# Pairing two batches per step in a two-layer graph network kernel

## The diff under test

A step of the loop now handles two batches, i and i+1. On TensorE the transposes of batches i-2 and i-1 stand together, and g of both is one product whose moving operand holds the transposed x1 of both batches, 512 columns instead of 256; ScalarE and VectorE round and subtract this g in two pieces of 512 columns, one for each half of g's rows and both batches. The transposes and g share a PSUM tile of two banks, ps_tg, in place of ps_x1T and ps_g. Tiles that live long have rings of four instead of three, the others (y, s, their squares and folds, g) rings of two. h is computed term by term over both halves. The order of operations on every engine is new in the loop, in the lead to it and in the end behind it, and loads and stores go out in pairs. The first pair step begins at batch 4, and g of batches 2 to 29 is computed in 14 pairs; batches 0, 1, 30 and 31 have a g product each.

```diff
-RING = 3
+RING = 4
...
-    LOOP_FIRST = 3 * RING
-    LOOP_END = (B - 2) // RING * RING
+    FIRST_PAIR = 4
+    LOOP_FIRST = 2 * RING
+    LOOP_END = (B - 4) // RING * RING
+    assert B % RING == 0
...
-        vg_h, vg_l = sb("vg_h", [P, C, 1 + RING, D], F32R), sb("vg_l", [P, C, 1 + RING, D], F32R)
+        vg_h, vg_l = sb("vg_h", [P, C, 1 + 2, D], F32R), sb("vg_l", [P, C, 1 + 2, D], F32R)
...
-        yT_h, yT_l = ring("yT_h", [P, C, N], F32R), ring("yT_l", [P, C, N], F32R)
+        yT_h, yT_l = two("yT_h", [P, C, N], F32R), two("yT_l", [P, C, N], F32R)
         r = ring("r", [P, T, D])
         x1 = ring("x1", [P, T, D])
-        x1T_h, x1T_l = ring("x1T_h", [P, C, N], F32R), ring("x1T_l", [P, C, N], F32R)
-        gT_h, gT_l = [vg_h[:, :, 1 + i] for i in range(RING)], [vg_l[:, :, 1 + i] for i in range(RING)]
+
+        x1T_all_h, x1T_all_l = sb("x1T_all_h", [P, C, RING, N], F32R), sb("x1T_all_l", [P, C, RING, N], F32R)
+        x1T_h, x1T_l = [x1T_all_h[:, :, i] for i in range(RING)], [x1T_all_l[:, :, i] for i in range(RING)]
+        gT_h, gT_l = [vg_h[:, :, 1 + i] for i in range(2)], [vg_l[:, :, 1 + i] for i in range(2)]
         v_h, v_l = ring("v_h", [P, T, D], F32R), ring("v_l", [P, T, D], F32R)
-        s = ring("s", [P, T, N])
-        s_h, s_l = ring("s_h", [P, T, N], F32R), ring("s_l", [P, T, N], F32R)
-        s_sq = ring("s_sq", [P, T, N])
-        fold = ring("fold", [P, N])
-        fold_h, fold_l = ring("fold_h", [P, N], F32R), ring("fold_l", [P, N], F32R)
-        ssq_diag = ring("ssq_diag", [P, T, P])
+        s = two("s", [P, T, N])
+        s_h, s_l = two("s_h", [P, T, N], F32R), two("s_l", [P, T, N], F32R)
+        s_sq = two("s_sq", [P, T, N])
+        fold = two("fold", [P, N])
+        fold_h, fold_l = two("fold_h", [P, N], F32R), two("fold_l", [P, N], F32R)
+        ssq_diag = two("ssq_diag", [P, T, P])
...
+        ps_y, ps_h, ps_ssq, ps_o = bank("ps_y"), bank("ps_h"), bank("ps_ssq"), bank("ps_o")
...
+        ps_tg = ctx.enter_context(nc.psum_tensor("ps_tg", [P, 2, 2, 256], F32))
...
+        def x1T_bank(b):
+            return ps_h[:] if b.last else ps_tg[:, b.side]
+
+        def g_bank(b):
+
+            return ps_ssq[:] if b.first else ps_tg[:, 1 - b.side]
...
+            def pair_step(at):
+                load_x(at(3))
+                if at(4):
+                    load_x(at(4))
+                store(at(-4))
+                store(at(-3))
...
-                product(ps_h, yT_h[b.slot], yT_l[b.slot], w_h, w_l,
-                        await_stat_lo=lambda: pe.wait_ge(yT_l_ready, b.b + 1)).then_inc(h_done, 1)
+                product_by_terms(ps_h, (yT_h[b.side], w_h, None), (yT_h[b.side], w_l, None),
+                                 (yT_l[b.side], w_h, lambda: pe.wait_ge(yT_l_ready, b.b + 1))).then_inc(h_done, 1)
 
             def x1_transpose(b):
-                if b.bank_reused:
-                    pe.wait_ge(x1T_l_ready, b.b)
+                if b.last:
+                    pe.wait_ge(r_ready, B)
+                    pe.wait_ge(last_x1_1_ready, 1)
+                elif b.fixed and b.b == 2:
+                    pe.wait_ge(gT_l_ready, 2)
+                elif not b.fixed or b.b > 2:
+                    pe.wait_ge(gT_l_ready, b.b - 1)
                 pe.wait_ge(x1_ready, b.b + 1)
-                if b.last:
-                    pe.wait_ge(last_x1_1_ready, 1)
-                transposed(ps_x1T, x1[b.slot]).then_inc(x1T_done, 1)
+                transposed(x1T_bank(b), x1[b.slot]).then_inc(x1T_done, 1)
 
             def g_product(b):
 
                 if b.first:
                     pe.wait_ge(a_l_ready, 1)
-                if b.bank_reused:
+                else:
+                    pe.wait_ge(x1T_l_ready, b.b)
                     pe.wait_ge(gT_l_ready, b.b)
                 pe.wait_ge(x1T_h_ready, b.b + 1)
-                product(ps_g, a_h, a_l, x1T_h[b.slot], x1T_l[b.slot],
+                product(g_bank(b), a_h, a_l, x1T_h[b.slot], x1T_l[b.slot],
                         await_mov_lo=lambda: pe.wait_ge(x1T_l_ready, b.b + 1)).then_inc(g_done, 1)
 
+            def g_pair(a):
+
+                pe.wait_ge(x1T_l_ready, a.b + 1)
+                pe.wait_ge(x1T_h_ready, a.b + 2)
+                both = slice(a.slot, a.slot + 2)
+                for j in range(2):
+                    cut = slice(j * P, (j + 1) * P)
+                    for c in range(2):
+                        nc.tensor.matmul(ps_tg[:, j], a_h[:, c, cut], x1T_all_h[:, c, both], start=(c == 0), stop=False)
+                    for c in range(2):
+                        nc.tensor.matmul(ps_tg[:, j], a_l[:, c, cut], x1T_all_h[:, c, both], start=False, stop=False)
+                    if j == 0:
+                        pe.wait_ge(x1T_l_ready, a.b + 2)
+                    for c in range(2):
+                        last = nc.tensor.matmul(ps_tg[:, j], a_h[:, c, cut], x1T_all_l[:, c, both], start=False, stop=(c == 1))
+                    last.then_inc(g_done, 1)
...
+            def pair_step(at):
+
+                sum_squares(at(-4))
+                x1_transpose(at(-2))
+                x1_transpose(at(-1))
+                h_product(at(0))
+                g_pair(at(-2))
+                o_product(at(-3))
+                y_product(at(1))
+                sum_squares(at(-3))
+                vr_product(at(-2))
+                h_product(at(1))
+                y_product(at(2))
+                o_product(at(-2))
+                vr_product(at(-1))
...
             g_product(batch(1))
-            x1_transpose(batch(2))
             h_product(batch(3))
             vr_product(batch(1))
-            sum_squares(batch(0))
+            y_product(batch(4))
             o_product(batch(0))
-            g_product(batch(2))
-            o_product(batch(1))
-            for i in range(4, LOOP_FIRST):
-                step(*(batch(i - lag) for lag in range(4)))
+            for i in range(FIRST_PAIR, LOOP_FIRST, 2):
+                pair_step(lambda d: batch(i + d))
             with pe.Fori(LOOP_FIRST // RING, LOOP_END // RING) as turn:
-                for k in range(RING):
-                    step(*(Batch(turn, k, lag) for lag in range(4)))
-            for i in range(LOOP_END, B):
-                step(*(batch(i - lag) for lag in range(4)))
+                for k in (0, 2):
+                    pair_step(lambda d: Batch(turn, k, -d))
+            for i in range(LOOP_END, B - 2, 2):
+                pair_step(lambda d: batch(i + d))
 
             last = batch(B - 1)
-
-            def between_halves():
-                x1_transpose(last)
-                sum_squares(batch(B - 3))
-            vr_product(batch(B - 2), between=between_halves)
+            sum_squares(batch(B - 6))
+            x1_transpose(batch(B - 4))
+            x1_transpose(batch(B - 3))
+            h_product(batch(B - 2))
+            g_pair(batch(B - 4))
+            o_product(batch(B - 5))
+            y_product(last)
+            sum_squares(batch(B - 5))
+            x1_transpose(batch(B - 2))
+            vr_product(batch(B - 4))
+            h_product(last)
+            g_product(batch(B - 2))
+            o_product(batch(B - 4))
+            vr_product(batch(B - 3), between=lambda: x1_transpose(last))
+            sum_squares(batch(B - 4))
             g_product(last)
-            pe.wait_ge(r_ready, B)
-            product(ps_h, x1T_h[last.slot], x1T_l[last.slot], wvT_h, wvT_l).then_inc(last_v_done, 1)
+            o_product(batch(B - 3))
+            vr_product(batch(B - 2))
+            sum_squares(batch(B - 3))
+            pe.wait_ge(r2_halves, 2 * (B - 3))
+            product(ps_o, x1T_h[last.slot], x1T_l[last.slot], wvT_h, wvT_l).then_inc(last_v_done, 1)
             pe.wait_ge(yT_l_ready, B)
             pe.wait_ge(gT_h_ready, B)
-            rel = x1T_h[last.slot], x1T_l[last.slot], gT_h[last.slot], gT_l[last.slot]
+            rel = x1T_h[last.slot], x1T_l[last.slot], gT_h[last.side], gT_l[last.side]
             product_half(0, ps_y, *rel, await_mov_lo=lambda: pe.wait_ge(gT_l_ready, B)).then_inc(last_rel_0_done, 1)
-            product_half(1, ps_g, *rel).then_inc(vr_done, 1)
+            product_half(1, ps_tg[:, 1], *rel).then_inc(vr_done, 1)
...
+            def g_pair_hi(a, j):
+                act.wait_ge(g_done, a.b + 1 + j)
+                act.wait_ge(vr_done, a.b)
+                nc.scalar.copy(vg_h[:, j, 1:3], ps_tg[:, j]).then_inc(gT_h_ready, 1)
...
+                x1T_hi(at(-2))
+                x1T_hi(at(-1))
+                row_norm(at(-4))
+                v_hi(at(-3))
+                s_hi(at(-3))
+                square(at(-3))
+                g_pair_hi(at(-2), 0)
+                g_pair_hi(at(-2), 1)
+                fold_hi(at(-3))
+                std_1(at(0))
+                layernorm_1(at(0))
+                y_hi(at(1))
+                row_norm(at(-3))
+                std_2(at(-4))
+                x_hi(at(3))
+                v_hi(at(-2))
+                s_hi(at(-2))
```

(222 more changed lines are left out.)

273 lines of the change are left out of this document (107 added, 166 removed).

## What the kernel has to compute

```python
def _layernorm(x, axis=-1, eps=1e-05):
    m = jnp.mean(x, axis=axis, keepdims=True)
    v = jnp.var(x, axis=axis, keepdims=True)
    return (x - m) / jnp.sqrt(v + eps)

# x: (32, 256, 256), adj: (256, 256), weight, Wq, Wk, Wv: (256, 256), all float32
def _L0_gnn_ref(x, adj, weight, bias):
    y = jnp.einsum('nm,bmd->bnd', adj, x)
    return jnp.einsum('bnd,do->bno', y, weight) + bias

def _L1_gnn_ref(x, adj, Wq, Wk, Wv):
    q = jnp.einsum('bnd,ed->bne', x, Wq)
    k = jnp.einsum('bnd,ed->bne', x, Wk)
    v = jnp.einsum('bnd,ed->bne', x, Wv)
    rel = adj.T[None, :, :] * jnp.einsum('bnd,bmd->bnm', q, k)
    rel = rel / jnp.linalg.norm(rel, axis=2, keepdims=True)
    return jnp.einsum('bnm,bmd->bnd', rel, v)

x = _layernorm(x + _L0_gnn_ref(x, adj, weight, bias))
x = _layernorm(x + _L1_gnn_ref(x, adj, Wq, Wk, Wv))
```

## The kernel as it stood

| | before |
|---|---|
| median of 3 runs | 311.97 us (311.27 to 313.16) |
| profiled execution: its own time | 312.35 us |
| profiled execution: span | 310.2 us |
| TensorE (PE) busy | 301.8 us, 97% |
| VectorE (DVE) busy | 255.9 us, 82% |
| ScalarE (ACT) busy | 190.4 us, 61% |
| GpSimd (POOL) busy | 198.7 us, 64% |
| share of PE in the chain that ended last | 89% |

### One profiled run, no edit

How to read it: one execution, slowest core, us unless ns; L and a number is a source line. 1 busy time by engine, 2 the same in 40 slices (tenths; PEclk the granted TensorE clock), 3 DMA queues, 4 the chain that set the end, 5 groups by cost and what they waited for, 6 DMA issues and landing times.

```text
span 310.2 us, 7343 instructions
## 1 busy us (share of the span) xinstructions
PE 301.8 (97%) x2172; PEld 283.5 (91%) x2172; DVE 255.9 (82%) x869; ACT 190.4 (61%) x422; POOL 198.7 (64%) x225
## 2 busy tenths in 40 slices
PE   7999999999999999999999999999999999999993
PEld 6899899999999999999999999999999999999892
DVE  2986688888888888888888888888888888888896
ACT  3466556665765665665666576566567566656561
POOL 2535566768666767776676867676776667686543
PEclk9999999999999999999999999999999999999998
DMA  6520002211022211012222011212101211200013
GB/s 194 162 69 3 0 1 70 68 69 41 31 68 70 70 68 52 26 57 68 68 68 67 35 33 68 68 68 68 45 34 57 68 68 68 68 34 2 35 61 110
DMA packets 10639, 18.41 MB, mean 59 GB/s; under 512 B 1152, under 2 KB 2304, under 8 KB 10624
## 3 DMA queue, kind: packets, MB, share of 16 engines
q1 hardware_dynamic: 10336, 17.96, 17.7%
q10 hardware_dynamic: 288, 0.26, 0.2%
HBM read 9.83 MB, written 8.39 MB: 59 GB/s over the span
## 4 chain that ended last, share of the span: by engine, by line
PE 89%; DVE 5%; ACT 3%; issue 2%; POOL 1%; DVEq 0%; POOLq 0%
PE ps_o L271 13%; PE ps_vr L326 9%; PE ps_vr L324 9%; PE ps_vr L330 9%; PE ps_h L249 5%; PE ps_h L257 5%; PE ps_h L253 5%; PE ps_g L253 5%; PE ps_g L257 5%; PE ps_g L249 5%; PE ps_y L253 4%; PE ps_x1T L279 4%; PE ps_y L249 4%; PE ps_y L257 4%; PE ps_ssq L349 1%
## 5 line engine op out<-in xcount | busy, mean ns | idle before, releaser
L974 POOL TENSOR_TENSOR s_l<-s,s_h 128x512 fp32r<-128x512 f32 x31 | 40.3, 1299 | 64.2 <-ACT s_h L546 64.2
L950 POOL TENSOR_TENSOR x_l<-x_in,x_h 128x512 fp32r<-128x512 f32 x30 | 38.7, 1290 | 19.0 <-ACT x_h L493 15.8
L513 ACT ACTIVATE x<-r,shift,rstd 128x256 f32<-128x256 f32 x63 | 34.5, 595 | 20.3 <-DVE shift L705 19.5
L522 ACT CAST x1T_h<-ps_x1T 128x512 fp32r<-128x512 f32 x32 | 18.8, 587 | 45.2 <-PE ps_x1T L279 45.2
L956 POOL TENSOR_TENSOR xb<-x_in,bias_in 128x512 f32<-128x512 f32 x32 | 41.7, 1305 | 4.4 <-DMA bias_in<-in_L_gnn_bias_dram 2.5
L324 PE MATMUL ps_vr<-vg_h,x1T_h 128*128 128x512 f32 x120 | 37.2, 391 | 0.0
L326 PE MATMUL ps_vr<-vg_h,x1T_l 128*128 128x512 f32 x120 | 37.2, 391 | 0.0
L330 PE MATMUL ps_vr<-vg_l,x1T_h 128*128 128x512 f32 x120 | 37.1, 390 | 0.0
L967 POOL TENSOR_SCALAR x<-r,rstd,shift 128x256 f32<-128x256 f32 x62 | 34.1, 561 | 1.8 <-DVE shift L780 1.7
L988 POOL TENSOR_TENSOR fold_l<-fold,fold_h 128x256 fp32r<-128x256 f32 x30 | 22.2, 739 | 16.3 <-ACT fold_h L556 16.3
L674 DVE TENSOR_TENSOR x1T_l<-ps_x1T,x1T_h 128x512 fp32r<-128x512 f32 x32 | 22.1, 692 | 11.4 <-ACT x1T_h L522 11.4
(11 more groups left out here) (184 smaller groups left out, 879.2 us busy)
## 6 DMA issues: line engine op xcount, KB each, us to landing
x_in<-in_x_dram SPq DMA_DIRECT2D x32, 256.0 KB, 2.7
out_dram<-x SPq DMA_DIRECT2D x31, 256.0 KB, 2.0
w_in<-in_L_gnn_weight_dram SPq DMA_DIRECT2D x1, 256.0 KB, 3.6
wq_in<-in_L_gnn_Wq_dram SPq DMA_DIRECT2D x1, 256.0 KB, 3.9
wk_in<-in_L_gnn_Wk_dram SPq DMA_DIRECT2D x1, 256.0 KB, 4.0
wv_in<-in_L_gnn_Wv_dram SPq DMA_DIRECT2D x1, 256.0 KB, 4.9
adj_in<-in_adj_dram ACTq DMA_DIRECT2D x1, 128.0 KB, 2.4
adj_in<-in_adj_dram SPq DMA_DIRECT2D x1, 128.0 KB, 2.9
```

The lines of the kernel that those rows point to most:

```text
L513: last = nc.scalar.activation(x1[b.slot][:, t], r[b.slot][:, t], ACT.Identity, bias=shift1[b.slot][:, t:t + 1], scale=rstd1[b.slot][:, t:t ...
L950: nc.gpsimd.tensor_tensor(x_l[b.slot][:], x_in[b.slot][:], x_h[b.slot][:].bitcast(F32), ALU.subtract).then_inc(x_l_ready, 1)
L974: nc.gpsimd.tensor_tensor(s_l[b.slot][:], s[b.slot][:], s_h[b.slot][:].bitcast(F32), ALU.subtract).then_inc(s_l_ready, 1)
```

## Forecast, written ahead of the run

The prediction took TensorE alone to set the loop's time. It summed -1.5 us for g, -0.6 us at the start and +0.7 us at the end to -1.4 us, so 310.6 us, within 308.8 to 314.0.

## Timing with the edit

Change in run time: +1.6%.

The changed kernel takes 317.19 us (median of 4 runs, 316.69 to 317.34) against 311.75 us of the kernel before on the same chip: ratio 1.0164, 95% interval 1.0129 to 1.0199. It is slower by 5.4 us; 310.6 us was forecast, with a range of 308.8 to 314.0.

A forecast was written before the change was run, and what follows sets the result against it.

The forecast's parts named there:

- What bounded the loop: Loop: TensorE alone sets the time, busy for all 18.30 us of two steps; only less TensorE work or a new wait matters.
- The saving of the 512 columns: g of a pair on TensorE: 2.75 us instead of 2.86 us, saving 0.11 us a pair, 1.5 us with 14 pairs.
- The rival: Pair steps: TensorE waits for the second fold's low part, 0.3 us in each of 13, 314.5 us; slower by over 0.5%: 0.25.
- The start: Lead to the loop: other work fills TensorE's 0.60 us wait for the low part of a fold, 0.6 us gained.
- The end: Behind the loop: VectorE's statistics of batch 29, 0.74 us, stand behind the last low parts of s, 0.7 us lost.

## Afterwards

### Why the prediction was wrong

**What bounded the loop.** The forecast said that TensorE alone sets the loop before, since it is busy for all 18.30 us of two steps, and that only its work or a new wait could move it. That was right, and it was also right that the pairing removes matmuls and keeps the full clock.

**The saving of the 512 columns.** It forecast 0.11 us a pair, 1.5 us in all. The mechanism is there and a little larger: with the loop freed of its wait, g of a pair in 256 columns instead of 512 made the pair step 18.35 instead of 18.21 us, 2.0 us in 14 pairs. The term was sized from g of one batch and from vr, and came out a quarter low. But in the changed kernel as it is the saving brings nothing: the same split of g left it at 317.6 us against 317.2.

**The step that failed: the loop was taken to be free of waits in the sum.** The forecast counted the loop as TensorE's work alone and left a new wait to the range. There was one in ten of the 13 pair steps, 0.2 to 0.3 us, and 0.1 us more until TensorE ran at its rate again. The pair step took 18.49 us in the mean instead of the forecast 18.19. So the loop lost 2.4 us where 1.5 us were to be gained (with the last pair of g behind it). The main cause of the loss in the loop is ScalarE's order: it rounds y of one batch only behind two halves of the first layer norm of another. VectorE idles 0.76 us for it, does the low part of y and a residual late, and weighs rel about 0.7 us after vr ended; the weighed rel (s), its low part on GpSimd and o's third term on TensorE follow. With that one rounding moved ahead of the layer norm, and nothing else, the kernel took 313.5 us instead of 317.2, and the pair step 18.21 us. That is 3.7 us, more than the loop's net 2.4 us, since the mended loop beats the loop of before (18.31 us for two steps) by 1.3 us.

**The rival was named at the wrong place.** As the strongest way to the other side the forecast named a wait for the low part of a fold behind VectorE's last shift of the step, 0.3 us in each of 13 steps and 314.5 us. The size of a wait per step was about right; its place was not. The forecast range ended at 314.0 us, below this rival's own time, and it held no rival for the end. In the changed kernel the row sums of the fold follow vr without a gap, and the wait is for the low part of s. The forecast argued with VectorE's sum of free time, 2.66 us in a pair, and did not follow one batch from vr to o. TensorE leaves only h, y and two terms of o there, 3.8 us, for weighing, two roundings and a subtraction. How tight that is was seen when the weighing was moved ahead of the residual on VectorE: the wait went over to the low part of v, and the kernel took 325.7 us.

**The start.** 0.6 us were forecast as gained, and the waits in one trace of each kernel give about 0.7: the row sums that waited 0.60 us have other work ahead of them. No run tested it, and the start of the first pair step spreads over 1.5 us between executions with the same lead, so this term is read and not shown.

**The end: right in its mechanism, far off in size.** 0.7 us were forecast as lost, for VectorE's statistics of batch 29 behind the last low parts of s. By the traces the end lost 3.4 us: VectorE's tail behind the last matmul is 1.3 us longer, and TensorE waits 2.3 us more, for x1 of batches 30 and 31, for v of batch 29 right behind its vr, and for the low part of the last v in a bank that the next product shares. None of these waits was in the sum: this is the second step that failed. With the work on batch 29 moved forward alone the kernel took 316.8 us, 0.4 us less and within the spread of the runs; by the traces the end was 1.0 us shorter. The same move made on top of the earlier weighing took 324.6 instead of 325.7 us, 1.05 us less and clear of the spread. With that, with the last layer norm ahead of a fold, and with the loop mended it took 312.1 us, as long as the kernel before (ratio 0.9989, 0.9972 to 1.0006). The remaining 2 us of the end are read from the trace, and their cause is argued and not shown. The wait for v of batch 29 stood in every run. The wait for the shared bank nearly went when the work on batch 29 was moved forward, but a new one of 0.65 us came at the first half of the same product (by the starts, 304.24 to 305.13 us less 0.24).

So the 5.4 us are: 3.7 us of waits in the loop from one place in ScalarE's order and 3.4 us at the end, less 1.3 us that the loop gains when it does not wait, and less 0.7 us at the start. That is 5.1 us, as much as the profiled spans differ. Runs show the 3.7 us and 1.4 of the 3.4 us; the other 2.0 us and the start are read from the traces.

### What to carry to other kernels

When TensorE is saturated by a few tenths of a microsecond and a change re-orders every engine, a sum of TensorE's work is only a lower bound, as it was here. Follow one batch from the product that ends to the product that needs it, through each engine's fixed order, and compare that with the work that TensorE has between the two. A wait is named by its last link. Here a move next to that link only shifted the wait and made it longer (325.7 us), and a move at an earlier place in the chain, where VectorE was idle, took it away (313.5 us). Go through the end behind a loop wait by wait, like a step of the loop: here it had its own order and its own sharing of banks, and cost 3.4 us.

### What was not expected of the hardware

A stream of float32r matmuls cost 120 ns at 256 columns and 229 ns at 512, at the full granted clock, so joining two products of 256 columns saves 11 ns of 240, 4 to 5%. And a wait of 0.2 to 0.3 us of TensorE shows as 0.15 us of idle time or as none in the profile, since matmuls still in flight count as busy: the changed loop looked 99% busy (18.46 of 18.61 us) and was late in ten of 13 steps; the distances of starts showed it.
